# Stage 1 of a split-precision matmul as three products of 256 columns a chunk, in one half of the PSUM bank

**Trace summary.** How to read it: one execution, slowest core, us unless ns; L and a number is a source line. 1 busy time by engine, 2 the same in 40 slices (tenths; PEclk the granted TensorE clock), 3 DMA queues, 4 the chain that set the end, 5 groups by cost and what they waited for, 6 DMA issues and landing times.

```text
span 425.1 us, 6885 instructions
## 1 busy us (share of the span) xinstructions
PE 415.3 (98%) x2349; PEld 386.9 (91%) x2349; DVE 223.0 (52%) x588; ACT 150.2 (35%) x314; POOL 7.7 (2%) x16
## 2 busy tenths in 40 slices
PE   4899999999999999999999999999999999999996
PEld 1789998899988999889998999989998899988996
DVE  2899955652475443843447534476155652475130
ACT  3666444231442314512254303433045231442002
POOL 0023000000000000000000000000000000000000
PEclk9699999999999999999999999999999999999999
DMA  4876944342242603417125151342424342210002
GB/s 144 345 286 221 330 175 150 135 151 96 101 147 99 233 24 138 148 49 247 49 99 190 43 210 49 140 156 84 163 70 143 132 154 93 104 44 0 0 0 99
DMA packets 20023, 55.69 MB, mean 131 GB/s; under 512 B 2352, under 2 KB 4400, under 8 KB 20016
## 3 DMA queue, kind: packets, MB, share of 16 engines
q1 hardware_dynamic: 15408, 47.23, 32.2%
q10 hardware_dynamic: 4608, 8.39, 5.1%
HBM read 47.22 MB, written 8.39 MB: 131 GB/s over the span
## 4 chain that ended last, share of the span: by engine, by line
PE 96%; DMA 1%; SPq 1%; ACT 0%; DVE 0%; issue 0%; ACTq 0%
PE acc L452 48%; PE acc L440 29%; PE acc L443 14%; PE acc L469 5%; DMA x_raw<-xT 1%; SPq L162 1%; PE acc L462 0%; ACT out_sb L274 0%; DVE x_hl L317 0%; ACT x_hl L222 0%; SPq L168 0%; SPq L169 0%; SPq L146 0%; ACTq L278 0%
## 5 line engine op out<-in xcount | busy, mean ns | idle before, releaser
L440 PE MATMUL acc<-x_hl,a_hl 128*128 128x512 f32 x512 | 183.9, 403 | 5.3 <-DVE x_hl L317 2.8
L452 PE MATMUL acc<-w_hl,y_h 128*128 128x384 f32 (+1 forms) x768 | 178.2, 340 | 0.0
L443 PE MATMUL acc<-x_hl,a_hl 128*128 128x256 f32 x512 | 144.9, 283 | 0.0
L452 PEld LDWEIGHTS acc<-w_hl,y_h 128*128 128x128 f32 x768 | 136.8, 188 | 1.0
L440 PEld LDWEIGHTS acc<-x_hl,a_hl 128*128 128x128 f32 x512 | 97.5, 190 | 30.1 <-DVE x_hl L317 3.1
L452 PE MATMUL acc<-w_hl,y_l 128*128 128x384 f32 (+1 forms) x384 | 109.0, 338 | 0.0
L443 PEld LDWEIGHTS acc<-x_hl,a_hl 128*128 128x128 f32 x512 | 98.0, 191 | 0.0
L236 ACT CAST a_hl<-a_raw 128x512 fp32r<-128x512 f32 x128 | 72.0, 618 | 47.3 <-PE acc L443 41.6
L324 DVE TENSOR_TENSOR a_hl<-a_raw,a_hl 128x512 fp32r<-128x512 f32 x128 | 81.3, 685 | 4.8 <-ACT a_hl L236 4.2
L452 PEld LDWEIGHTS acc<-w_hl,y_l 128*128 128x128 f32 x384 | 70.6, 188 | 0.0
L338 DVE TENSOR_TENSOR y_tmp<-acc,x_raw 128x256 f32<-128x256 f32 x64 | 27.1, 424 | 69.9 <-PE acc L443 69.5
(11 more groups left out here) (36 smaller groups left out, 116.4 us busy)
## 6 DMA issues: line engine op xcount, KB each, us to landing
a_raw<-w_adapt SPq DMA_DIRECT2D x63, 512.0 KB, 3.8
x_raw<-xT SPq DMA_DIRECT2D x32, 256.0 KB, 4.7
out<-out_sb ACTq DMA_DIRECT2D x16, 320.0 KB, 2.2
res_raw<-w_res SPq DMA_DIRECT2D x8, 580.0 KB, 6.2
out<-out_sb ACTq DMA_DIRECT2D x16, 192.0 KB, 1.9
a_raw<-w_adapt SPq DMA_DIRECT2D x2, 256.0 KB, 2.7
out_sb<-b_lora SPq DMA_DIRECT2D x1, 512.0 KB, 4.7
lang_sb<-lang_ids SPq DMA_DIRECT2D x1, 4.0 KB, 6.6
```

The source lines that it names most:

```text
L440: nc.tensor.matmul(acc1[:, o % 2, :], a_hl[:, o % HL, 0, ko], x_hl[:, k, :, :].rearrange("p h n -> p (h n)"), start=(k == 0), stop=False)
L443: last = nc.tensor.matmul(acc1[:, o % 2, 0:TOK], a_hl[:, o % HL, 1, ko], x_hl[:, k, 0, :], start=False, stop=(k == K - 1))
L452: last = nc.tensor.matmul(acc2[:, t, s, 0:SEG_N[s]], y[:, k, tok], w_hl[:, k, h, SEG_AT[s]:SEG_AT[s] + SEG_N[s]], start=(k == 0 and y is y ...
```

**Starting point.**

| quantity | value |
|---|---|
| median of three runs | 425.99 us |
| profiled execution, span in the trace | 425.1 us |
| TensorE matmul busy | 415.3 us (98%), 2349 instructions |
| TensorE weight load busy | 386.9 us (91%), 2349 instructions |
| VectorE busy | 223.0 us (52%) |
| ScalarE busy | 150.2 us (35%) |
| stage 1 products, 512 columns | 512, 403 ns each |
| stage 1 products, 256 columns | 512, 283 ns each |

**Task.**

```python
x = x + einsum('bij,bkj->bik', x, weight[adapter_ids])      # stage 1
base = einsum('btd,od->bto', x, W)                          # stage 2
logits = einsum('btd,ed->bte', x, Wr) + bias                # top 2 of 8 experts, softmax -> gates
h = einsum('btd,erd->bter', x, A)
x = x + base + 2.0 * einsum('bter,bte,eor->bto', h, gates, B)
```

**Patch.** The 512-column product becomes two of 256 columns, and all three products of a chunk add into columns 0 to 255 of the tile's PSUM bank. VectorE's second addition and its semaphore go.

```diff
@@ vector engine, stage1
                     dve.wait_ge(s1_done, b * OT + o + 1)
-                    nc.vector.tensor_tensor(y, acc1[:, o % 2, 0:TOK], x_raw[:, o, :], ALU.add).then_inc(y_part, 1)
-                    dve.wait_ge(y_part, b * OT + o + 1)
-                    nc.vector.tensor_tensor(y, acc1[:, o % 2, TOK:2 * TOK], y, ALU.add).then_inc(y_sum, 1)
+                    nc.vector.tensor_tensor(y, acc1[:, o % 2, 0:TOK], x_raw[:, o, :], ALU.add).then_inc(y_sum, 1)
@@ tensor engine, stage1
-                        nc.tensor.matmul(acc1[:, o % 2, :], a_hl[:, o % HL, 0, ko],
-                                         x_hl[:, k, :, :].rearrange("p h n -> p (h n)"),
-                                         start=(k == 0), stop=False)
-                        last = nc.tensor.matmul(acc1[:, o % 2, 0:TOK], a_hl[:, o % HL, 1, ko],
-                                                x_hl[:, k, 0, :], start=False, stop=(k == K - 1))
+                        for a, x in ((0, 0), (0, 1), (1, 0)):
+                            last = nc.tensor.matmul(acc1[:, o % 2, 0:TOK], a_hl[:, o % HL, a, ko], x_hl[:, k, x, :],
+                                                    start=(k == 0 and a == 0 and x == 0),
+                                                    stop=(k == K - 1 and a == 1))
                     last.then_inc(s1_done, 1)
```

More of the change, by code:

```diff
@@ L116, in build @@
         s1_done = sem("s1_done")
-        y_part = sem("y_part")
         y_sum = sem("y_sum")
```

**Effect.** Change in run time: +0.84%.

The changed kernel takes 429.05 us (median of 5 runs, 428.03 to 429.8) against 425.99 us (median of 5 runs, 424.65 to 426.74). The ratio is 1.0084, with a 95% interval of 1.0061 to 1.0108: about 3 us slower. It was forecast at 426.0 us, with 428.8 us as the upper bound.

A forecast was written before the change was run, and what follows sets the result against it. TensorE was taken to bound the kernel nearly throughout. The change summed to 512 x (0.35 - 0.35) = 0 us on TensorE and 0 on VectorE, so 426.0 us, range 424.3 to 428.8 us.

The forecast's parts named there:

- TensorE bounds the kernel, and only the distance between products counts: Whole kernel: TensorE bounds nearly throughout; stage 1 products hold 29% and 14% of the chain, and product-to-product distance sets the time.
- The 64 VectorE additions lie on no path and count for 0 us: Stage 1: removing 64 additions of 425 ns, 27.2 us of VectorE, gains nothing; TensorE needs a tile's sum two tiles later.
- A product of 256 columns covers the load of the next: Stage 1 on TensorE: 512 added weight loads hide behind products, though one load is recorded with 191 ns; cost 0 us.
- 512 x (0.35 - 0.35) = 0 us: Stage 1 on TensorE: a chunk takes 0.35 us before and 0.35 us in the new form, so 512 replacements add nothing.
- the witness: Low-rank product: three 256-column products, own loads, same PSUM columns, run from 210.58 to 210.93 us, taken as 0.35 us a chunk.
- The way to slower that was named: Stage 1: a long run lets loads or instruction supply fall behind, 10 ns per added product, 5 us, ending at 431 us.
- Its chance of 0.13: Whole kernel: the forecast chance, 0.13, that the change makes it slower by over 0.5%.

**Why the prediction was wrong.**

Main cause: the change makes stage 1 load weights and start a product three times a chunk (128 input features of one output tile) instead of twice, and TensorE, which nothing else holds up there, takes 360.0 ns for a chunk instead of 353.3. Each product with its load costs 13.3 ns beyond its columns; the pair of 512 and 256 columns had already paid half of the added 13.3 ns, as it cost 6.7 ns more than two equal products. With the products split alone, and the old PSUM layout and both VectorE additions kept, the kernel took 429.51 us against 425.64 us for the kernel before on the same chip, the whole loss. The 64 chunks of a batch element, 6.7 ns each, make the 0.43 us by which stage 1 grew (22.61 to 23.04 us).

- TensorE bounds the kernel, and only the distance between products counts: right. In stage 1 of the fifth batch element, before and after, its granted clock was 1.00 and it was never idle.
- The 64 VectorE additions lie on no path and count for 0 us: right. With the second addition alone left out the kernel took 426.12 us, ratio 1.0006 (0.9992 to 1.002); after the change VectorE merely waits longer for TensorE (88.7 us ahead of its addition).
- A product of 256 columns covers the load of the next, so the sum is 512 x (0.35 - 0.35) = 0 us: this step failed. A load is indeed covered for the most part (191 ns recorded, 120 ns from product to product), but not free. With other widths put into the changed kernel, three equal products of 256 columns hold 40.0 ns beyond their 320 ns of columns, and two of 384 hold 26.7 ns, so each further product costs 13.3 ns. By that the change should have cost 512 x 13.3 ns = 6.8 us; it cost 512 x 6.7 ns = 3.4 us, because the kernel before already paid 6.7 ns a chunk extra: pairs of unequal widths, 512+256 or 448+320, took 353.3 ns where the equal pair took 346.7 ns. Why unequal neighbours cost this wasn't found.
- What hid it was the witness. The three products of 256 columns that were taken as the new form stand behind products of 384 columns, at distances of 116, 118 and 117 ns, 351 in all, and the other fifteen such triples of the trace take 351 or 352. Rounding to 0.01 us didn't matter: unrounded, 351 against 353.3 ns shows no loss either. Only a longer run reaches 360 ns. In a kernel whose eight tiles take products of eight widths, from 512 down to 128 columns, the tile of 256 columns begins with 118, 117 and 117 ns and then goes on with 120 in every place:

```
tile of 256 columns, distances in ns:  118 117 117 120 120 120 120 120 120 120 ... 120
```

- That a product isn't free beyond its columns stood in the kernel before. In stage 2 its 96 products, 48 of 392 columns and 48 of 384, took 16.97 us, while their 37,248 columns at 2.4 GHz are 15.52 us: 15.1 ns more for each. The nine products of the low-rank part, 3072 columns, took 1.40 us against 1.28, 13.3 ns more for each.
- The way to slower that was named, that a long run of short products lets the loads fall behind, at 10 ns each and 431 us, had the right sign and place. The runs showed 6.7 ns each. Its chance of 0.13 was too low: a sum of zero stood on three neighbouring products, and an error of 10 ns in a chunk, one unit of the rows, is 5 us when multiplied by 512, more than the whole range allowed.
- Of the 3.4 us, 3.0 us arrive: batch elements 1 to 7 take 0.43 us more each, while the first waits for its data. The forecast median of 426.0 us was short by 3.05 us.

That the repeated weights or the shared PSUM columns might be at fault was tried and fell. With the products of a chunk in the order high·high, low·high, high·low, so that no load repeats the one before, the kernel took 429.41 us; with the high·low product kept in the right half of the bank it took 429.51 us. Stage 1 took 23.04 us in both, as in the changed kernel.

That the 13.3 ns belong to the load is the best reading and not shown by itself: with 64 weight columns in place of 128 they fell to 6.7 ns, but such products also fill half as many output partitions.

The Trainium skill, page "TensorE: Matmul & The Clock Gate", section "Back-to-back issue gap", gives N/2.4 + 2.5 ns for an isolated product, 109.2 ns at 256 columns as an estimate from it; in this stream with a load ahead of each product it is 120.0 ns, and the measurement decides. The bfloat16 products that warm the engine up at the start of the kernel before come near that formula: the last six, of 512 columns and each with its load, start 216 ns apart.

The section "LDWEIGHTS (loading the stationary operand)" of the same page of the Trainium skill puts a load at its number of columns over 1.2 GHz, which gives, as an estimate, 107 ns for 128 columns and 53 ns for 64. That agrees with the floor seen here: 110 ns for products of 192 and of 128 columns with 128 weight columns, and no such floor with 64 weight columns, where a product took 60 ns. The recorded durations of the loads, 192 and 134 ns, are longer than these estimates.

**What to carry to other kernels.**

On a kernel whose TensorE is never idle, count products as well as columns: here each product with its load cost 13.3 ns on top of its columns at the full clock, so a wide product that reads two operands side by side is worth a whole VectorE pass that nobody waits for. That price was measured with float32 operands split into high and low parts, and 128 weight columns; the bfloat16 products at the start show 2.7 ns instead. Widths of at least 256 columns stayed clear of the floor of 110 ns for a product, and a chunk cut into 320+320+128 paid for it (402 ns against 360 for three of 256). When a forecast is a small difference times several hundred, read the distances over a long steady run, and not over three neighbours behind products of another width.

**What the runs showed that was not expected.**

- The cut of a chunk's 768 columns matters by how equal it is: 384+384 took 346.7 ns, 512+256 about 353 and 448+320 also 353.3, in the same kernel at the same granted clock of 1.00. The cut into 384+384 was timed for its widths alone: the sum of the kernel needs 512 columns with the high weights and 256 with the low ones.
- The excess of a product follows its weight columns: 13.3 ns with 128, 6.7 ns with 64. The last six bfloat16 products of 512 columns at the start of the kernel before, each with a load of 128 weight columns, have 2.7 ns (216 ns apart, less 213.3). Their operands are all zeros, and no run tells whether the type or something else makes the difference.
- The first products of 256 columns behind wider ones were at 117 ns, and the steady distance was 120 ns.
- At the low clock the excess is absent: in the first tile of the kernel before, where the granted clock was 0.50, a pair takes 0.43 + 0.21 = 0.64 us on the chain in order of time, which is its 768 columns at 1.2 GHz and nothing more.

```profile
13.39 0.43 PE acc L440
13.82 0.21 PE acc L443
14.03 0.43 PE acc L440
```
